# Spreading softmax reciprocals over the array: three half-width pieces in place of full-width products

**Profile.** The page is one execution under the profiler, slowest core; times in us unless marked ns, Lnnn a source line. Parts: engine busy times, 40 slices in busy tenths (PEclk is TensorE's granted clock), DMA queues, the critical chain, the costliest instruction groups (busy, mean ns, idle before and its releaser), DMA issues.

```text
span 1229.8 us, 25004 instructions
## 1 busy us (share of the span) xinstructions
PE 1007.4 (82%) x7836; PEld 736.0 (60%) x7836; DVE 830.4 (68%) x2028; ACT 560.1 (46%) x2140; POOL 577.5 (47%) x731
## 2 busy tenths in 40 slices
PE   2699999999938992899999989999999988387750
PEld 1476667666627982555665556776667666276650
DVE  3788889887544553677777778888889865243334
ACT  0455555556513330555555545555555555132210
POOL 1414556455360006755664322345556434457772
PEclk9899999999978996899999999999999998699985
DMA  9122223111014552000000011322221100133315
GB/s 265 55 70 83 79 93 109 60 41 37 20 37 113 143 137 60 20 18 19 19 19 14 1 44 44 95 84 87 79 94 58 58 17 22 53 92 97 96 48 171
DMA packets 95709, 84.59 MB, mean 69 GB/s; under 512 B 15256, under 2 KB 78373, under 8 KB 95584
## 3 DMA queue, kind: packets, MB, share of 16 engines
q1 hardware_dynamic: 67200, 56.42, 15.2%
q0 software_dynamic: 9216, 17.34, 4.5%
q10 hardware_dynamic: 19168, 9.25, 2.7%
HBM read 39.22 MB, written 24.91 MB: 52 GB/s over the span
## 4 chain that ended last, share of the span: by engine, by line
PE 58%; DVE 13%; issue 9%; POOL 9%; SPq 4%; ACT 4%; DMA 3%; POOLq 0%; ACTq 0%; DVEq 0%
PE ps L898 11%; PE ps L853 7%; PE ps L915 7%; PE ps L783 6%; PE ps L880 6%; POOL answers L1794 5%; PE ps L817 4%; PE ps L805 3%; PE ps L845 3%; ACT prob L1483 3%; DVE shift L1171 3%; SPq L734 2%; PE ps L998 2%; DVE xn L1098 2%; PE ps L926 2%
## 5 line engine op out<-in xcount | busy, mean ns | idle before, releaser
L1483 ACT ACTIVATE prob<-ps,shift 128x128 f32<-128x128 f32 (+1 forms) x768 | 312.4, 421 | 123.3 <-DVE shift L1171 122.8
L1171 DVE TENSOR_REDUCE shift<-ps 128x4 f32<-128x512 f32 (+1 forms) x192 | 182.6, 951 | 50.9 <-PE ps L853 24.4
L898 PE MATMUL ps<-tb,prob 128*128 128x128 f32 x1152 | 171.7, 285 | 0.8 <-ACT prob L1483 0.8
L898 PEld LDWEIGHTS ps<-tb,prob 128*128 128x128 f32 x1152 | 123.9, 142 | 64.8 <-issue 61.0
L1176 DVE COPY pT<-ps 128x512 f32<-128x512 f32 x192 | 131.7, 686 | 44.8 <-PE ps L898 44.7
L1483 ACT ACTIVATION_READ_ACCUMULATOR prob<-ps,shift 128x1 f32 x768 | 158.5, 206 | 0.0
L1709 POOL DMA_INDIRECT routed<-row_out,row_at x128 | 129.0, 1008 | 28.1 <-issue 23.2
L915 PE MATMUL ps<-pT,v 128*64 128x256 f32 x768 | 112.5, 399 | 11.7 <-issue 8.7
L1512 ACT ACTIVATE yraw<-ps 128x256 f32<-128x256 f32 x128 | 49.2, 384 | 157.1 <-PE ps L915 156.8
L853 PE MATMUL ps<-keyT,qT 64*128 64x256 f32 (+1 forms) x1024 | 119.8, 353 | 0.0
L1794 POOL DMA_INDIRECT answers<-yraw,qT x96 | 94.5, 985 | 50.0 <-issue 28.0
(11 more groups left out here) (167 smaller groups left out, 1808.8 us busy)
## 6 DMA issues: line engine op xcount, KB each, us to landing
swapped<-rot_b SPq DMA_DIRECT2D x160, 128.0 KB, 2.1
qT<-routed SPq DMA_DIRECT2D x192, 68.0 KB, 1.9
shared<-in_w_up SPq DMA_DIRECT2D x32, 256.0 KB
by_block<-yraw ACTq DMA_DIRECT2D x24, 256.0 KB, 2.4
shared<-in_w_down SPq DMA_DIRECT2D x32, 128.0 KB
shared<-answers SPq DMA_DIRECT2D x8, 512.0 KB, 6.8
routed<-nothing ACTq DMA_DIRECT2D x1, 2244.0 KB, 11.3
routed<-row_out,row_at POOLq DMA_INDIRECT x128, 2.4
```

Of the source, the lines that this page charges most:

```text
L898: last = pe.transpose(ps[:, BANK_SIDE + bank, h * P:(h + 1) * P], prob[:, s % 4, h, c * P:(c + 1) * P], ident)
L1171: dve.tensor_reduce(shift[:, lt % 2, 4 * g:4 * g + 4], score_view(L, s, lt), AX.X, ALU.max, negate=True)\
L1483: last = act.activation(prob[:, s % 4, h, 0:keys(lt)], score_view(L, s, lt)[:, h, :], ACT.Exp, bias=shift[:, lt % 2, one:one + 1], accum_o ...
```

**Starting point.**

| what | before |
|---|---|
| median of three runs | 1231.73 us (1231.06 to 1233.68) |
| the profiled execution's own time | 1232.13 us |
| its span in the profile | 1229.8 us |
| TensorE matmul (PE) busy | 1007.4 us, 82% |
| TensorE weight load (PEld) busy | 736.0 us, 60% |
| VectorE (DVE) busy | 830.4 us, 68% |
| ScalarE (ACT) busy | 560.1 us, 46% |
| GpSimd (POOL) busy | 577.5 us, 47% |
| spread, matmul L805 | 1024 entries, median 273 ns each |
| spread, weight load L805 | 1024 entries, median 137 ns each |

**Reference program.**

```python
logits = jnp.einsum('bhqd,bhkd->bhqk', q, k) / math.sqrt(DH)     # H = 16, DH = 64
logits = jnp.where(mask, -jnp.inf, logits)
lse = jax.nn.logsumexp(logits, axis=-1, keepdims=True)
denom_log = jnp.logaddexp(lse, attn_sink.reshape(1, H, 1, 1))
attn = jnp.exp(logits - denom_log)
y = jnp.einsum('bhqk,bhkd->bhqd', attn, v)
y = y.transpose(0, 2, 1, 3).reshape(B, T, H * DH)
x = x + (y @ proj_w + proj_b)
```

**Modification.** The reciprocal of a sum is split into three pieces. The upper 16 bits of an f32 value are a bf16 value; subtracting it leaves a remainder, whose upper 16 bits are the second piece, and so on: the three add up to the f32 value. VectorE makes the two remainders with two subtractions of 128x16 elements. TensorE reads the upper halves in place, as bf16 views of `rinv`, and spreads each piece by a bf16 product with the bf16 identity, the three added in PSUM. The order of the products is by block of 128 columns, piece, then side. The kernel's middle layer only gets a new index to the same data.

```diff
-        rinv = sb("rinv", [P, 2, H])
+        rinv = sb("rinv", [P, 2, PIECES, H])
+        pieces = rinv[:, :, :, :].rearrange("p s a h -> p (s a h)").bitcast(BF16)\
+            .rearrange("p (s a h two) -> p s a h two", s=2, a=PIECES, two=2)[:, :, :, :, 1]
...
                             for n in range(4):
-                                for side in range(2):
-                                    h = 8 * half + 4 * (n // 2) + 2 * side + n % 2
-                                    last = pe.matmul(misc[DH * side:DH * side + DH, n * P:(n + 1) * P],
-                                                     rinv[:, lt % 2, h:h + 1].broadcast_to([P, DH]), ident,
-                                                     start=True, stop=True)
+                                for a in range(PIECES):
+                                    for side in range(2):
+                                        h = 8 * half + 4 * (n // 2) + 2 * side + n % 2
+                                        last = pe.matmul(misc[DH * side:DH * side + DH, n * P:(n + 1) * P],
+                                                         pieces[:, lt % 2, a, h:h + 1].broadcast_to([P, DH]),
+                                                         mk[:, B_ID:B_ID + P], start=a == 0, stop=a == PIECES - 1)
...
-                        dve.reciprocal(rinv[:, lt % 2, :], denom[:, lt % 2, :]).then_inc(S["rinv_ready"], 1)
+                        dve.reciprocal(rinv[:, lt % 2, 0, :], denom[:, lt % 2, :]).then_inc(S["inverse"], 1)
+                        for n in range(1, PIECES):
+                            dve.wait_ge(*S.at("inverse" if n == 1 else "remainder", tile + 1))
+                            dve.tensor_tensor(rinv[:, lt % 2, n, :], rinv[:, lt % 2, n - 1, :], pieces[:, lt % 2, n - 1, :],
+                                              ALU.subtract).then_inc(S["remainder" if n == 1 else "rinv_ready"], 1)
```

More of the change, by code:

```diff
@@ L96 @@
 B_BASE = B_ONE + P
+PIECES = 3
 B_END = B_BASE + E
@@ L178 @@
     pT_full=(8, 8), pT_ready=(8, 8), pT1_ready=(4, 4), yraw_ready=(8, 2), y_full=(0, 2), sink_diff=(2, 2), sink_shift=(2, 2),
-    sink_exp=(2, 2), denom=(2, 2), inverse=(0, 2), rinv_ready=(2, 2), null_step=(0, 2), yT_ready=(4, 2), vz_zero=(0, 1),
+    sink_exp=(2, 2), denom=(2, 2), inverse=(2, 2), remainder=(2, 0), rinv_ready=(2, 2), null_step=(0, 2), yT_ready=(4, 2), vz_zero=(0, 1),
     base_ready=(1, 0), x1_ready=(2, 2), square_ready=(2, 0), rms_step=(2, 0), h2_ready=(2, 0), h2T_ready=(2, 0),
@@ L1199, in normaliser @@
                     dve.wait_ge(*S.at("denom", tile + 1))
-                    dve.reciprocal(rinv[:, lt % 2, :], denom[:, lt % 2, :]).then_inc(S["inverse"], 1)
+                    dve.reciprocal(rinv[:, lt % 2, 0, :], denom[:, lt % 2, :]).then_inc(S["inverse"], 1)
                     dve.wait_ge(*S.at("inverse", tile + 1))
                     dve.tensor_copy(rinv_wide[:, lt % 2, :, :].rearrange("p (h g) d -> p h g d", g=G),
-                                    rinv[:, lt % 2, :].rearrange("p (g h) -> p h g", g=G).unsqueeze(3).broadcast_to([P, 4, G, VD]))\
+                                    rinv[:, lt % 2, 0, :].rearrange("p (g h) -> p h g", g=G).unsqueeze(3).broadcast_to([P, 4, G, VD]))\
                         .then_inc(S["rinv_ready"], 1)
```

**Effect.** The edit cost 0.65% of the run time.

| what | before | after |
|---|---|---|
| median | 1231.61 us (1229.7 to 1236.4, 6 runs) | 1239.76 us (1234.42 to 1244.06, 6 runs) |
| ratio after to before | | 1.0065, 95% interval 1.0042 to 1.0088 |
| span of the profiled run | 1229.8 us | 1238.7 us |
| mean granted TensorE clock of it | 0.933 | 0.927 |

The account below looks back on a forecast made before the run. The prediction took TensorE's gapless chain of waits to bound the spread in the stretch read. It summed 1231.7 - 6 (products) + 2 (VectorE) to about 1228 us, 8 times in 10 between 1215 and 1249.

Parts of the forecast that it names:

- The products: Spread in feed-forward attention: 48 half-width passes at 33 ns replace 32 at 59 ns, 0.32 us less a tile, 6 us counted.
- the six tenths: Share of what the spread gains or loses that counts: about 37 us on the chain against 61 us for 32 spreads.
- the alternating of sides: In the spread, changing array sides at every pass lets two run together: 55/2, 28 ns a pass, taken as 33 ns.
- The rival of the prediction: Spread's 64-column weights load serially at 54 ns: 0.7 us more a tile, kernel near 1247 us; slower by over 0.2%: 0.34.
- VectorE's term: Two subtractions a tile in feed-forward attention plus hand-overs: about 0.45 us, 14 us in all, of which 2 us charged.

**Why the prediction was wrong.**

The prediction was 1228 us, slightly faster than before; the kernel took 1239.76 us, slower by 0.65%. The time lies in the stated range, but on the other side of before.

**The main cause.** The kernel works in frames; in half of the frames with a spread TensorE also computes scores against 256 keys ("wide"), in the others against 128 ("narrow"). In a wide frame of the changed kernel TensorE has less to do in the spread and starts it later, and it waits 2.45 us, in one of them 2.79, where it had waited 1.65. Behind four of these frames the granted clock fell to 1.2 GHz for 3.4 us, which cost 1.5 to 1.6 us each: 6.2 of the 8.5 us that the traces show within the two feed-forward attentions. The rest, 2.3 us, is the delay of VectorE by the two subtractions, less what the products win. With extra passes put into those waits, and nothing else changed, no such stretch was left in two traces, and the kernel took 1237.35 us beside 1240.69 for the changed kernel on the same chip (by the means of all executions on both chips 3.2 us less, standard error 1.1). The forecast's first failed step is here: it had no term for the clock, so nothing for the 6.2 us.

**The products, right as a term by itself, in part by luck.** It was argued that half width and alternating sides bring a pass from 59 to 33 ns, and that this is worth 6 us at the end. A half of the spread, 24 passes, took 0.86 us with a last entry of 0.22 us, so (0.86 - 0.22) / 23 = 28 ns a pass. With the products alone, without the subtractions, the kernel took 1229.35 us against 1232.95, ratio 0.9957, which is 5.3 us (the medians are 3.6 us apart). The size came out near the forecast from two steps that were off and cancelled: a spread on the chain got 0.44 us shorter where 0.32 was forecast, and the six tenths of it that were to count, a share of the chain averaged over the span, were in truth all of it in a narrow frame and nothing in a wide one. The stretch of the trace on which the forecast rests held one spread, in a narrow frame.

What the alternating of sides adds is not shown. The argument was that passes in the old order overlap only where the side changes. But the old order already ran at about twice the pace of a lone full-width pass (59 against 112 ns), and the new one runs at twice the pace of a lone half-width pass (28 against 55 ns). The starts in the traces say the same: before, passes of a spread start in pairs, 6 to 7 ns apart with 102 to 103 ns to the next pair; after, about 4 ns apart with about 52 ns to the next. So half width is enough to account for the gain. No run has half-width passes in the old order.

**The rival of the prediction did not come.** It had the 64-column weights load one after another at the 54 ns a load of the kernel before, which would have made the kernel slower. The loads of 24 passes took 0.70 us together with a last one of 0.11 us, so they follow each other at (0.70 - 0.11) / 23 = 26 ns. The Trainium skill, "TensorE: Matmul & The Clock Gate", section on LDWEIGHTS, gives a load as columns / 1.2 in ns, an estimate of 53 ns for 64 columns. The trace shows half of that as the pace, and it has the loads start in pairs too, 3 to 4 ns apart and then some 52 ns to the next pair, so two loads ran beside each other. The Trainium skill, "TensorEngine Tiling (Array Packing)", section "Key Properties", says that different tiles of the array can load and multiply in parallel; the pairs of loads and of passes agree. The 54 ns of the kernel before were no load time either: its loads start in pairs, 6 to 7 ns apart, in step with the passes.

**VectorE's term was the step that failed in size.** Its work was sized well (0.42 us more a tile, 0.45 forecast), but only 2 us of 14 were charged, since VectorE is seldom what the chain waits for at the spread. With the subtractions alone and the old products the kernel took 1238.33 us against 1232.95, ratio 1.0038: 4.7 us (the medians are 5.4 us apart). In a narrow frame with a spread VectorE had been busy for 4.68 of 5.00 us before the change, nearly as full as TensorE with 5.00, though the chain named TensorE alone; a chain shows one binding engine, not how close the second is.

**The terms were added, and do not add.** Within the two feed-forward attentions and without the half-clock stretches, products alone give -6.9 us and subtractions alone +5.6, together -1.3; the changed kernel has +2.3. In a narrow frame the products alone are worth -0.44 us and the subtractions alone +0.06, both together -0.04: once VectorE is late, it sets the frame, and a shorter spread only lets TensorE wait.

**What stays open.** Which wide frame is followed by half clock is not settled. With the subtractions alone TensorE was busy for 2.76 of 5.20 us in one wide frame, and the clock held there and in all others of its kind; with the products alone it was busy for 3.15 of 5.20 us in the same frame, and the clock held there but fell behind two others. Busy time by itself does not order the cases. One thing is common to all eleven falls in the three traces that have any: TensorE had waited 0.86 to 0.87 us between the two halves of the spread and 1.25 to 1.26 us after the second. Where the half-width passes were missing (0.64 and 1.02 us) or the first of these waits was filled (0.12 us), none came. But 13 frames with both long waits were not followed by a fall, so the two waits are not enough.

**What to carry to other kernels.**

Where two engines are both full in a frame, price a change that moves work from one to the other by doing each part alone: here the half-width products alone were worth -0.43%, the subtractions alone +0.38%, and both together +0.65%. Look at each kind of frame for itself; a share of the chain over the span hides that one kind keeps all of a gain and the other none. And a TensorE that gets done sooner, in a stretch where it waits for others, may lose more by its clock in the next stretch than it won.

**What the runs showed of the hardware.**

- The granted clock fell from 2.4 to 1.2 GHz for 3.4 us with no wait of TensorE longer than 1.26 us ahead of it; at the place looked at the waits were 0.66, 0.87 and 1.26 us. The Trainium skill, "TensorE: Matmul & The Clock Gate", section "A second HAM failure mode: psum-queue depth-cycling", tells of a kernel in which frequent short idle times between groups of matmuls make the clock go back and forth; this trace agrees.
- Passes of 128 columns that fill one half of the array at a time started in pairs in either order: full-width ones, with both passes of a product on one side in a row, a pair every 109 ns; half-width ones on alternating sides, a pair every 56 ns.
- Three added passes of 512 columns, 0.64 us, put into a wait left no stretch at half clock behind a wide frame's spread in three traces, where the same kernels without them had four, five and two. In the changed kernel the time fell with it (1240.69 to 1237.35 us, a gain that the times of that chip alone do not prove); without them no gain could be seen (0.9957 to 0.9965), as there were only two such stretches to save and four frames in which nothing waited.
